# Two layer norms taken quarter by quarter, and the first load of a pair issued ahead of the second quarter's write

### Which function is being tuned?

```python
def _layernorm(x, axis=-1, eps=1e-05):
    m = jnp.mean(x, axis=axis, keepdims=True)
    v = jnp.var(x, axis=axis, keepdims=True)
    return (x - m) / jnp.sqrt(v + eps)

h = _L0_tok_ref(x)                              # tokens from the signal
h = h + _L0_attn_ref(_layernorm(h), ...)        # softmax attention, 8 heads
h = h + _L0_ffn_ref(_layernorm(h), ...)         # mixture of experts, which itself ends in a layer norm
h = h + _L1_attn_ref(_layernorm(h), ...)        # linear attention
h = h + _L1_ffn_ref(_layernorm(h), ...)         # shared and gated experts

# in _L0_ffn_ref, x is the normed h: routing is by the mean over a sequence's tokens
logits = jnp.mean(x, axis=1) @ Wr + br
routing_weights = jax.nn.softmax(logits, axis=-1)
...
out = jnp.einsum('ne,end->nd', w_dense, y).reshape(B, S, D)
out = _layer_norm(out + x, gamma, beta)

# in _L1_attn_ref
flat = x.reshape(n, d, hw)                      # the normed h, read flat as 64 rows of 255
keys = jnp.einsum('kd,ndl->nkl', Wk, flat) + bk[None, :, None]
queries = jnp.einsum('kd,ndl->nkl', Wq, flat) + bq[None, :, None]
values = jnp.einsum('vd,ndl->nvl', Wv, flat) + bv[None, :, None]
```

### What does the change do?

In routing and for `anorm`, the loops over four quarters of each step (center all, sum all, scale all; square all, root all) are replaced by an interleaved order, in which a quarter is summed and scaled while the following ones are still to be centered. On SP's queue, the first pair's load goes ahead of the write of the second quarter. `onorm` keeps its order. The helper functions called (`vector_center`, `vector_sum`, `vector_scale`, `scalar_square`, `scalar_rstd`) were there before and issue the same instructions.

```diff
             @blk.scalar
             def _(act):
                 nc.scalar.preload_act_table_set("natural_log_exp_and_others")
-                fnorm.scalar()
+                fnorm.scalar_square(0)
+                for n in range(1, QUARTERS):
+                    fnorm.scalar_square(n)
+                    fnorm.scalar_rstd(n - 1)
+                fnorm.scalar_rstd(QUARTERS - 1)
                 fturn.scalar(fnorm.done)
                 fturn.scalar_copies(range(1))
...
             @blk.vector
             def _(vec):
-                fnorm.vector()
+                for n in range(2):
+                    fnorm.vector_center(n)
+                fnorm.vector_sum(0)
+                for n in range(2, QUARTERS):
+                    fnorm.vector_center(n)
+                    fnorm.vector_scale(n - 2)
+                    fnorm.vector_sum(n - 1)
+                fnorm.vector_scale(QUARTERS - 2)
+                fnorm.vector_sum(QUARTERS - 1)
+                fnorm.vector_scale(QUARTERS - 1)
                 fturn.vector()
...
                     write(0)
 
                     sp.dma_start(back_scratch[:, NT, :], XN[0:B, 0, :]).then_inc(dummies_written, 16)
-                    write(1)
                     sp.wait_ge(dummies_written, 16)
                     load(0)
+                    write(1)
                     load(1)
                     write(2)
                     load(2)
...
                     onorm.scalar()
-                    anorm.scalar()
+                    anorm.scalar_square(0)
+                    for n in range(1, QUARTERS):
+                        anorm.scalar_square(n)
+                        anorm.scalar_rstd(n - 1)
+                    anorm.scalar_rstd(QUARTERS - 1)
...
-                    anorm.vector(add_ffn)
+                    for n in range(2):
+                        add_ffn(n)
+                        anorm.vector_center(n)
+                    anorm.vector_sum(0)
+                    for n in range(2, QUARTERS):
+                        add_ffn(n)
+                        anorm.vector_center(n)
+                        anorm.vector_scale(n - 2)
+                        anorm.vector_sum(n - 1)
+                    anorm.vector_scale(QUARTERS - 2)
+                    anorm.vector_sum(QUARTERS - 1)
+                    anorm.vector_scale(QUARTERS - 1)
```

### What does the profiler show before the change?

How to read it: one execution, slowest core, us unless ns; L and a number is a source line. 1 busy time by engine, 2 the same in 40 slices (tenths; PEclk the granted TensorE clock), 3 DMA queues, 4 the chain that set the end, 5 groups by cost and what they waited for, 6 DMA issues and landing times. The chain is left out here.

```text
span 687.0 us, 15648 instructions
## 1 busy us (share of the span) xinstructions
PE 546.6 (80%) x5111; PEld 350.9 (51%) x5111; DVE 468.1 (68%) x970; ACT 453.8 (66%) x984; POOL 153.5 (22%) x159
## 2 busy tenths in 40 slices
PE   4505779999999999999999992739703867897996
PEld 2304345556566656566565641718602545665674
DVE  0897586877677777777778724675696687946354
ACT  1767776788887788888778773617632435664563
POOL 0403052433332223333123040310105002100000
PEclk9957999999999999999999996568955998999999
DMA  8000843544443553443553101000014211100000
GB/s 135 0 0 12 216 99 93 141 118 118 101 125 99 139 136 96 114 116 99 133 139 111 30 3 24 5 0 1 1 32 97 61 34 35 25 10 11 13 11 15
DMA packets 62934, 47.19 MB, mean 69 GB/s; under 512 B 28391, under 2 KB 56498, under 8 KB 62770
## 3 DMA queue, kind: packets, MB, share of 16 engines
q1 hardware_dynamic: 61642, 46.20, 27.2%
q10 hardware_dynamic: 1256, 0.53, 0.4%
HBM read 30.59 MB, written 15.72 MB: 67 GB/s over the span
## 5 line engine op out<-in xcount | busy, mean ns | idle before, releaser
L933 DVE TENSOR_REDUCE NM<-PS 128x2 f32<-128x510 f32 x256 | 169.2, 684 | 75.7 <-PE PS L710 73.8
L848 ACT ACTIVATE EX<-PS 128x512 f32<-128x512 f32 x256 | 148.3, 593 | 49.1 <-PE PS L719 46.7
L710 PE MATMUL PS<-KS,QS 96*128 96x255 bf16 x512 | 98.2, 273 | 3.4 <-DVE NM L933 3.0
L719 PE MATMUL PS<-QS,KS 99*128 99x256 bf16 x512 | 99.1, 276 | 1.9 <-ACT EX L848 0.8
L734 PE MATMUL PS<-EX,ones 128*32 128x256 f32 (+1 forms) x1024 | 69.5, 389 | 0.0
L719 PEld LDWEIGHTS PS<-QS,KS 99*128 99x128 bf16 x512 | 37.9, 97 | 60.8 <-issue 35.8
L734 PE MATMUL PS<-EX,V 128*32 128x256 f32 (+1 forms) x1024 | 68.7, 385 | 0.0
L710 PEld LDWEIGHTS PS<-KS,QS 96*128 96x128 bf16 x512 | 47.9, 98 | 15.7 <-DVE NM L933 8.3
L1032 POOL TENSOR_TENSOR O<-AH 128x256 f32<-128x256 f32 x32 | 23.3, 729 | 141.8 <-DVE AH L954 141.7
L558 POOL TENSOR_TENSOR QR<-QR,QP 128x512 f32<-128x512 f32 x28 | 32.5, 1162 | 92.2 <-ACT QR L808 91.9
L734 PEld LDWEIGHTS PS<-EX,V 128*32 128x32 f32 (+1 forms) x1024 | 27.2, 109 | 23.8 <-issue 12.4
(11 more groups left out here) (300 smaller groups left out, 1102.5 us busy)
## 6 DMA issues: line engine op xcount, KB each, us to landing
parts_scratch<-QP SPq DMA_DIRECT2D x32, 384.0 KB, 3.0
QS<-parts_scratch SPq DMA_DIRECT2D x32, 192.0 KB, 3.2
KS<-parts_scratch SPq DMA_DIRECT2D x32, 192.0 KB, 3.4
QS<-parts_scratch SPq DMA_DIRECT2D x32, 128.0 KB, 3.1
KS<-parts_scratch SPq DMA_DIRECT2D x32, 128.0 KB, 3.2
QS<-parts_scratch SPq DMA_DIRECT2D x32, 64.0 KB, 3.1
KS<-parts_scratch SPq DMA_DIRECT2D x32, 64.0 KB, 3.0
WF<-k SPq DMA_DIRECT2D x2, 657.0 KB, 6.9
```

What stands on the lines that cost most here:

```text
L710: mm = nc.tensor.matmul(PS[:, s % 2, NTP * j:NTP * j + NT], QS[t.p][0:STACK, s, TP * j:TP * j + TP], KS[t.p][0:STACK, s, 0:NT], start=True ...
L719: mm = nc.tensor.matmul(PS[:, 2 + s % 2, NTP * j:NTP * j + NTP], KS[t.p][:, ORDER[s], TP * j:TP * j + TP], QS[t.p][:, ORDER[s], :], start= ...
L848: nc.scalar.activation(EX[s // 4 % 2][:, s % 4].rearrange("p j t -> p (j t)"), PS[:, 2 + s % 2, :], ACT.Exp).then_inc(exps_ready, 1)
L933: nc.vector.tensor_reduce(NM[:, s, :], PS[:, s % 2, :].rearrange("p (j k) -> p j k", j=2)[:, :, 0:NT], AX.X, ALU.max, negate=True).then_in ...
```

### How fast was the old version?

| | |
|---|---|
| median of three executions | 691.77 us (688.43 to 693.93) |
| the profiled execution | 688.82 us, span 687.0 us |
| TensorE busy | 546.6 us (80% of the span) |
| VectorE busy | 468.1 us (68%) |
| ScalarE busy | 453.8 us (66%) |
| GpSimd busy | 153.5 us (22%) |

### What was expected?

The path to the first queries was taken to run through VectorE's norm, the dummy write, the load of FL and TensorE. Gains of 3.9 us there and 0.9 in routing, 4.8 of 691.8, gave 687.0 us, between 683.0 and 690.5.

### Faster or slower?

Change in run time: -0.69%.

| | before | after |
|---|---|---|
| median of 20 executions | 694.02 us (688.43 to 696.63) | 689.22 us (684.65 to 693.64) |
| ratio, 95% interval | | 0.9931 (0.991 to 0.9951) |
| span of the profiled execution | 687.0 us | 683.1 us |
| TensorE busy | 546.6 us | 547.0 us |
| VectorE busy | 468.1 us | 469.4 us |

The kernel is 4.8 us, or 0.7%, faster. The busy times hardly move: the change takes no work away, it moves waits. The lines of the code are shifted by up to 28 in the kernel after (L1256 is now L1260, L1687 is L1700, L1994 is L2022).

What follows compares the result with a forecast made beforehand.

Steps and rivals of the forecast that it cites:

- The first pair's data is there about 4.9 us earlier: Second norm behind the experts: first quarter scaled at 515.7 instead of 520.6 us, so FL is there at about 521.4.
- VectorE, with two more waits of 0.7 us for ScalarE's root, becomes the later of the two: Second norm: the last two scalings each wait some 0.7 us, so VectorE is free at about 524.0, after FL.
- 3.9 us won in the second norm, as VectorE's own work stays the same: First queries of the second norm's path: their start moves from 527.75 to about 523.9 us, 3.9 us won.
- In routing the means begin 3 us earlier, wait for the last quarter, which is scaled 1.4 us later, and so end 1.9 us earlier: Routing: TensorE's means, 6.98 us from the first scaled quarter on, end about 1.9 us earlier, near 438.4.
- The late bf16 splits take 1.0 us of that back: Routing: ScalarE's bf16 copies start almost 3 us later and hold the transposes; 0.9 of the 1.9 us is kept.
- The second quarter's write behind the load costs nothing: SP's queue at the second norm: only the third pair needs that write, so issuing it after the load costs nothing.
- Nothing behind it is tied to another clock: Behind the first queries: nothing is tied to another clock, beside the 3.9 us won there.

### Why was the prediction right, and where its terms were not?

The kernel went from 694.02 to 689.22 us (ratio 0.9931, 0.991 to 0.9951), for 4.8 us of gain forecast. The time itself lies 2.2 us above the forecast of 687.0, because that started from a median of three of the kernel before, 691.77. **The main cause is that both interleaved norms let their consumers start earlier, the routing's transposes by 1.9 us and the first queries of the linear attention by 2.9 us in the traces: with the norm of routing interleaved alone the ratio was 0.997 (0.9944 to 0.9996), with the second norm and SP's order alone it was 0.9955 (0.9932 to 0.9979), and the two gains of 2.1 and 3.1 us add up to the measured one within the intervals.** That the sum of the forecast came out to the tenth is luck: two of its terms missed by 1.0 us each, in opposite directions.

1. *The first pair's data is there about 4.9 us earlier.* Right. The forecast put the arrival of `FL` 15.2 us behind the first add of the experts' result; TensorE started on it at 519.33 - 503.78 = 15.55 us, where it had been 526.44 - 506.19 = 20.25, so it came 4.7 us earlier.

2. *VectorE, with two more waits of 0.7 us for ScalarE's root, becomes the later of the two.* Right in kind: both waits are in the timeline, each with 0.61 us of idle time, and the 5.08 us of idle time ahead of the first queries is gone.

3. *3.9 us won in the second norm, as VectorE's own work stays the same.* Mis-sized: it was 21.56 - 18.65 = 2.91 us, and the step that failed is that the work stays the same. Four of the operations on 128x512 with two inputs took 1.20, 0.82, 0.93 and 1.15 us instead of 0.68 or 0.69 us, 1.36 us in all. They ran at the same time as GpSimd's chain on the expert biases (10.6 us long, from 512.54 on). The timeline of VectorE and GpSimd in the kernel after, for the longest of them and for one that was not stretched:

```profile
513.76 0.78 POOL L1590 TENSOR_TENSOR OBR<-OB 3x320 f32<-3x320 f32 x1
...
513.89 1.20 DVE L1996 TENSOR_TENSOR XR<-XR,GA 128x512 f32<-128x512 f32 x1
...
516.69 4.41 POOL L1594 TENSOR_SCALAR OB<-OB,ident 3x320 bf16<-3x320 bf16 x3
516.70 0.70 DVE L1109 SCALAR_TENSOR_TENSOR XN<-st,H 128x512 f32<-128x512 f32 x1
```

   With GpSimd held back until the norm was done, all four took 0.68 or 0.69 us and the first queries came 17.27 us behind the first add, 1.38 us sooner. So the contention cost 1.4 us; without it the forecast, which put the first queries 17.7 us behind the first add, would have been 0.4 us too late. In the kernel before, the same chain had fallen mostly on VectorE's sums, which have one input, and on the idle time, and had stretched two operations:

```profile
516.30 0.78 POOL L1577 TENSOR_TENSOR OBR<-OB 3x320 f32<-3x320 f32 x1
516.67 0.96 DVE L1095 SCALAR_TENSOR_TENSOR XN<-st,H 128x512 f32<-128x512 f32 x1
...
519.93 2.73 DVE L1102 TENSOR_TENSOR XN<-XN,st 128x512 f32<-128x512 f32 x4
```

   The centering took 0.96 instead of 0.69 us, and the four scalings 2.73 where those of routing took 2.48. These 0.52 us were in the forecast already, as it started from the end of the norm before; the other 0.84 us are nearly all of what it missed (18.65 against 17.7 us). The Trainium skill, page "SBUF — State Buffer", section "SBUF: two separate sides", states that VectorE operations with two SBUF inputs and GpSimd's reads take turns on one shared pair of ports, the one that comes first holding it for its whole instruction. With that, the trace agrees in part: the 1.20 us operation starts 0.13 us behind a GpSimd operation that ends at 514.54, and ends about 0.55 us past that, and the sums in the same stretch stay at 0.68 us. But the centering at 516.70, 0.01 us behind the start of a GpSimd operation, took 0.70 us, and a scaling at 519.46, while GpSimd was still in the same line, 0.69 us. So not every operation with two inputs is stretched, and what decides it is not shown.

4. *In routing the means begin 3 us earlier, wait for the last quarter, which is scaled 1.4 us later, and so end 1.9 us earlier.* The end is right, 15.48 us after the norm's start before and 13.58 after, but by luck: neither hold was the one forecast. The means began only 1.9 us earlier (6.57 us behind the norm's start instead of 8.50), because TensorE, with the first quarter scaled at 430.43, had to wait for the last of the block's loads until 431.74. In return they never waited for the last quarter, which was scaled 1.4 us later, as forecast, at 436.73, some 0.3 us before its turn (an estimate from the even pace of the means, 7.01 us from 431.74 on).

5. *The late bf16 splits take 1.0 us of that back.* This step failed. ScalarE started its copies 10.74 us behind the norm's start instead of 8.38, but its second copies came out from 438.6 on, one every 0.54 us, while TensorE, at the lower clock, needs about 0.9 us for the eight transposes of a quarter. The first splits were ready when the means ended at 438.75, and the product of the loads began 443.32 - 425.17 = 18.15 us behind the norm's start instead of 444.79 - 424.77 = 20.02. All of the 1.9 us stayed, as far as the profiled execution of before goes. In a second execution of the old order, with the second norm changed alone, TensorE's clock rose earlier and routing took 27.4 us instead of 28.1. In the new order it took 26.2 or 26.3 us in all four traces; the term is 1.1 to 1.9 us.

6. *The second quarter's write behind the load costs nothing.* Right, and the order is worth something: with both norms interleaved and the write put back ahead of the first load, the first queries came 1.0 us later (19.65 us behind the first add instead of 18.65), as SP's queue is served in order: its write waited for the second quarter's scaling and was issued 14.5 us behind the first add, the first load 0.8 us behind it.

7. *Nothing behind it is tied to another clock.* The program has nothing of that kind, but the part behind the first queries took 687.0 - 527.75 = 159.25 us before and 683.1 - 522.43 = 160.67 after. The whole of the two profiled spans closes with it: +0.40 before routing, -1.85 routing, -0.96 the experts, -2.91 the second norm, +1.42 behind it, -3.90 us in all. The +1.42 and the -0.96 lie well within what the same code shows from one execution to the next, with TensorE's granted clock: the stage of the experts took 34.53 us before (0.90), 33.57 with the change (0.94), 38.05 with GpSimd's chain held back and 38.06 with routing alone changed (both 0.77), and the part behind the first queries took 158.7 us with the second norm changed alone and 162.9 us with SP's old order, at granted clocks of 0.91 and 0.89 (0.92 before, 0.88 with the change). That the change has no part in them is likely by this, not shown. The profiled span alone, 3.9 us shorter, would have been a poor measure; the 20 executions and the two halves are what carry the 4.8 us.

### What carries over to other kernels?

When stages of a pipeline are interleaved so that the first chunk comes out early, count the new waits on the partner engine for the last chunks, and compare the speed of each consumer with that of its supplier chunk by chunk: a late start costs nothing where the supplier is faster (0.54 us a quarter for ScalarE's copies against 0.9 us for TensorE's transposes here). Look too at the waits that the old order hid: here a load became what the means waited for, for 1.3 us. An engine whose work shares the moment with yours is part of the price too: the meeting of VectorE's two-input operations with GpSimd's running chain cost 1.4 of the 4.3 us that the second norm would have won, and one semaphore wait ahead of that chain took the cost away in the trace of that stretch. In-order DMA queues want the request that can go first to be issued first (1.0 us here, with the first load ahead of the second write).

### What did the runs show of the hardware?

- VectorE's `tensor_tensor` on 128x512 f32 takes 0.68 us alone and up to 1.20 us while GpSimd works on a small tile of 3 partitions; a reduce with one input stays at 0.68 us. With the change, GpSimd's own cast of 3x320 took 0.88 and 0.79 us beside VectorE's norm, and 0.44 and 0.46 us behind it; its `tensor_tensor` on the same tile was no shorter there (0.78 and 1.11 us beside it, 0.99 and 0.78 behind it).
- TensorE's granted clock is low (0.50, 1.2 GHz) when the experts begin, and when it rises differs from execution to execution. It rose some 4 us behind the first weights' copy (460.14) in the kernel after, and some 17.6 us behind it (462.56) in that with GpSimd held back, by the means 0.56 and 0.68 of the stretches in which it rose (columns: stretch, its length, TensorE busy with instructions, granted clock, DMA share, GB/s), first of the kernel after:

```profile
460.00:465.00 5.00, 3.39 (x19) 0.56 0.02 5
465.00:470.00 5.00, 5.00 (x49) 1.00 0.00 0
```

  and then of that with GpSimd held back:

```profile
467.00:472.00 5.00, 5.00 (x26) 0.50 0.00 0
472.00:477.00 5.00, 5.00 (x26) 0.50 0.00 0
477.00:482.00 5.00, 5.00 (x35) 0.68 0.00 0
```

  At 0.50 TensorE shows 26 instructions in 5 us and is never idle; at 1.00 it shows 49. That one stretch makes 33.57 or 38.05 us of the same code, about as much as the whole change is worth. The Trainium skill, page "TensorE: Matmul & The Clock Gate", section "What's actually happening", says that the chip's watch on the array's activity runs freely and does not restart with a kernel, so that the transition varies from run to run, by 500 ns either way. That the clock rose at different times in the same code is shown here, and by far more, some 13 us; that a free-running watch is the reason is not.
